# Attention slots regrouped: dense products in even slots, value products in odd ones, and the maxima moved in two transfers a half by ScalarE

### Which function is being tuned?

```python
# 16 batches of 256 tokens, 256 features, 16 heads of 16; t is the condition (16 x 64)
def _ada_rmsnorm(x, t, gamma_w, beta_w):
    return (t @ gamma_w.T)[:, None, :] * _rmsnorm(x) + (t @ beta_w.T)[:, None, :]
def _attention(x, W_q, W_k, W_v, W_o):
    q = split(x @ W_q.T)
    k = split(x @ W_k.T)
    v = split(x @ W_v.T)
    attn = jax.nn.softmax(scale * jnp.einsum('bnqd,bnkd->bnqk', q, k), axis=-1)
    o = jnp.einsum('bnqk,bnkd->bnqd', attn, v)
    return o.transpose(0, 2, 1, 3).reshape(b, l, dm) @ W_o.T
x = x + (t @ attn_alpha_w.T)[:, None, :] * _attention(_ada_rmsnorm(x, ...), W_q, W_k, W_v, W_o)
n = _ada_rmsnorm(x, t, ffn_gamma_w, ffn_beta_w)
x = x + (t @ ffn_alpha_w.T)[:, None, :] * (silu(n @ gate_w.T) * (n @ hidden_w.T) @ out_w.T + out_b)
# then a layer norm of x with weight and bias, plus tanh(t @ lin_w.T + lin_b), scaled and shifted again
```

### Which lines change?

Three things change together. In TensorE's stream the value product moves to the odd slots (with that of the last group now in slot 1), and the dense products and transposes move to the even ones: the V product from slot 1 to 0, the transposes of tokens from 0 to 2, those of the values from 3 to 2, the second query product and the transposes of the normed values from 5 to 4, the second key product and the output product from 7 to 6. The maxima of a half leave in two transfers instead of four, and ScalarE issues them instead of SyncE, between its exponential and its copy of a value product; for this the maxima are written twice ahead of the transpose and one VectorE operation turns the doubled rows into high and low parts. ScalarE's copies no longer wait for the split of the maxima; TensorE waits for it instead ahead of two of the value products.

```diff
...
@@ -99,8 +99,10 @@
         qs = [sb(f"qs{p}", [P, SLOTS, L], f32r) for p in range(2)]
         ks = [sb(f"ks{p}", [P, SLOTS, L], f32r) for p in range(2)]
         v = [sb(f"v{p}", [P, TT, HEADS, 2 * DH]) for p in range(2)]
-        neg_max = sb("neg_max", [P, HALVES, 2, HS, TT])
-        nmt = [sb(f"nmt{n}", [HROWS, 2, P], f32r) for n in range(HALVES)]
+        neg_max = sb("neg_max", [P, HALVES, 2, 2, HS, TT])
+        nmt = [sb(f"nmt{n}", [HROWS, P], f32r) for n in range(HALVES)]
+        max_hi = sb("max_hi", [HROWS, P], f32r)
+        low_rows = sb("low_rows", [HROWS, 1])
         prob = sb("prob", [P, RING, TT, L])
         pv_sb = sb("pv_sb", [P, 2, NG, L])
         rec = sb("rec", [P, TT, HEADS])
...
@@ -283,14 +286,6 @@
                     wait(sp, st_ready[HS * half + HS - 1], b - 1)
                     apart(sp)
-            def load_maxima(half, b, par):
-
-                wait(sp, m_split[half], b + 1)
-                for e in range(2):
-                    for part in range(2):
-                        row = STK * e + ROWS + part
-                        sp.dma_start(plain(qs[par][row:row + 1, HS * half:HS * (half + 1), :]).rearrange("o s (t q) -> o (s t) q", q=P),
-                                     plain(nmt[half][HS * TT * e:HS * TT * (e + 1), part, :])).then_inc(m_in[half][par], 16)
             def step(i, p):
                 q = 1 - p
@@ -298,8 +293,6 @@
                     stacks_free(1, i + 1)
                     gather(0, qs, q_out, 1, i + 1, q)
                     gather(1, ks, k_out, 1, i + 1, q)
-                if has(i):
-                    load_maxima(1, i, p)
                 if isinstance(i, int) and i == 0:
                     sp.wait_ge(crow_st, 16)
@@ -327,8 +320,6 @@
                     if isinstance(i, int) and i == -2:
                         gather(0, qs, q_out, 1, i + 2, p)
                         gather(1, ks, k_out, 1, i + 2, p)
-                if has(i + 1):
-                    load_maxima(0, i + 1, q)
                 if has(i + 3):
                     if has(i + 1):
@@ -508,9 +499,17 @@
                 sc.activation(prob[:, k:k + 2, :, :].rearrange("p k t q -> p (k t q)"), st[:].rearrange("p e n -> p (e n)"),
                               ACT.Exp, scale=SCALE).then_inc(exp_done[u], 1)
-            def copy_pv(grp, b, par, split, n):
-
-                wait(act, split, n)
+            def load_maxima(half, b, par):
+
+                wait(act, m_split[half], b + 1)
+                wait(act, st_ready[HS * half + HS - 1], b - 1)
+                for e in range(2):
+                    row = STK * e + ROWS
+                    act.dma_start(plain(qs[par][row:row + 2, HS * half:HS * (half + 1), :]).rearrange("o s q -> o (s q)"),
+                                 plain(nmt[half][2 * HS * TT * e:2 * HS * TT * (e + 1), :])).then_inc(m_in[half][par], 16)
+
+            def copy_pv(grp, b, par):
+
                 wait(act, pv_ready[grp], b + 1)
                 sc.activation(pv_sb[:, par, grp, :], acc, ACT.Copy).then_inc(pv_done[grp], 1)
@@ -520,19 +519,20 @@
                     if has(i):
                         exponentials(u, i)
                     if u == 1:
+                        if has(i):
+                            load_maxima(1, i, p)
                         if has(i - 1):
-
-                            copy_pv(NG - 1, i - 1, q, m_split[1], i + 1 if has(i) else i)
-                        if has_norm(i + 3):
-                            normed(g_b, 2 if isinstance(i, int) and i + 3 >= B else 0, norm_batch(i + 3), i + 3)
-                    if u == 2 and has(i + 1):
-                        wait(act, v_ready, i + 2)
-                        if isinstance(i, int) and i == -1:
-                            act.wait_ge(v_ones, 2)
-                        sc.activation(v[q][:, :, :, 0:DH], g_a[:].rearrange("p (t h d) -> p t h d", t=TT, h=HEADS),
-                                      ACT.Copy).then_inc(v_done, 1)
+                            copy_pv(NG - 1, i - 1, q)
+                        if has(i + 1):
+                            wait(act, v_ready, i + 2)
+                            if isinstance(i, int) and i == -1:
+                                act.wait_ge(v_ones, 2)
+                            sc.activation(v[q][:, :, :, 0:DH], g_a[:].rearrange("p (t h d) -> p t h d", t=TT, h=HEADS),
+                                          ACT.Copy).then_inc(v_done, 1)
+                    if u == 2 and has_norm(i + 3):
+                        normed(g_b, 2 if isinstance(i, int) and i + 3 >= B else 0, norm_batch(i + 3), i + 3)
                     if u == 3 and has(i):
-                        copy_pv(0, i, p, m_split[1], i + 1)
+                        copy_pv(0, i, p)
                     if u == 4:
                         if has(i + 4):
                             wait_dma(act, x_in, i + 4, p, 1)
@@ -546,9 +546,10 @@
                         act.wait_ge(cond_sum, 1)
                         sc.activation(row_tmp[1], row_tmp[0], ACT.Tanh).then_inc(cond_tanh, 1)
                     if u == 5:
+                        if has(i + 1):
+                            load_maxima(0, i + 1, q)
                         if has(i):
-
-                            copy_pv(1, i, p, m_split[0], i + 2 if has(i + 1) else i + 1)
+                            copy_pv(1, i, p)
                         if has(i - 1):
                             wait(act, ot_ready, i)
                             sc.activation(ot[:, 0, :, :], g_c[:].rearrange("p (m q) -> p m q", m=KT), ACT.Copy).then_inc(ot_hi, 1)
...
@@ -647,15 +650,21 @@
             def maxima(u, b):
                 wait(dve, mx_ready[u], b + 1)
-                ve.reduce_max(neg_max[:, u // HS, :, u % HS, :], mx[:].rearrange("p e (t k) -> p e t k", t=TT),
+                ve.reduce_max(neg_max[:, u // HS, :, 0, u % HS, :], mx[:].rearrange("p e (t k) -> p e t k", t=TT),
                               AX.X, negate=True).then_inc(max_done[u], 1)
+            def repeat_maxima(half, b):
+
+                for u in range(HS * half, HS * half + HS):
+                    wait(dve, max_done[u], b + 1)
+                ve.tensor_copy(neg_max[:, half, :, 1, :, :], neg_max[:, half, :, 0, :, :]).then_inc(max_twice[half], 1)
+
             def split_maxima(half, b):
                 wait(dve, mt_ready[half], b + 1)
-                ve.tensor_copy(nmt[half][:, 0, :], max_t).then_inc(m_hi[half], 1)
+                ve.tensor_copy(max_hi[:], max_t).then_inc(m_hi[half], 1)
                 wait(dve, m_hi[half], b + 1)
-                ve.tensor_tensor(nmt[half][:, 1, :], max_t, plain(nmt[half][:, 0, :]), ALU.subtract).then_inc(m_split[half], 1)
+                ve.scalar_tensor_tensor(nmt[half][:], plain(max_hi[:]), low_rows[:, 0:1], max_t, ALU.mult, ALU.add).then_inc(m_split[half], 1)
             def low_part(dst, src, hi, done, n):
...
@@ -693,16 +702,17 @@
                         low_part(qn, g_b, q_hi, q_split, i + 4)
                     if has(i + 1):
                         maxima(u, i + 1)
+                        if u % HS == HS - 1:
+                            repeat_maxima(u // HS, i + 1)
                     if u == 0:
+                        if has(i):
+                            split_maxima(1, i)
                         if has(i - 2):
                             add_up(i - 2, p)
-                        if has(i):
-                            split_maxima(1, i)
-                    if u == 4:
-                        if has(i - 1):
-                            divide(1, g_a, i)
-                        if has(i + 1):
-                            split_maxima(0, i + 1)
+                    if u == 3 and has(i - 1):
+                        divide(1, g_a, i)
+                    if u == 4 and has(i + 1):
+                        split_maxima(0, i + 1)
                     if u == 7 and has(i + 3):
                         low_part(kn, g_a, k_hi, k_split, i + 4)
                 if isinstance(i, int) and i == -FRONT:
@@ -826,8 +836,8 @@
                                lambda r, k: w_attn[:, w, r, k, :], KT)
             def transposed_maxima(half, b):
-                wait(pe, max_done[HS * half + HS - 1], b + 1)
-                te.transpose(max_t, neg_max[:, half, :, :, :].rearrange("p e s t -> p (e s t)"), ident[:]).then_inc(mt_ready[half], 1)
+                wait(pe, max_twice[half], b + 1)
+                te.transpose(max_t, neg_max[:, half].rearrange("p e a s t -> p (e a s t)"), ident[:]).then_inc(mt_ready[half], 1)
             def transposed_values(t, dst, i, par):
@@ -842,9 +852,21 @@
                 if u == 0:
                     if has(i):
-                        if not has(i - 1):
+                        if has(i - 1):
+                            wait(pe, pv_done[NG - 2], i)
+                        else:
                             wait(pe, m_split[0], i + 1)
                         transposed_maxima(1, i)
+                    if has(i + 1):
+                        if has(i + 2):
```

(76 more changed lines are left out.)

### What does the profiler show before the change?

The page is one execution under the profiler, slowest core; times in us unless marked ns, Lnnn a source line. Parts: engine busy times, 40 slices in busy tenths (PEclk is TensorE's granted clock), DMA queues, the critical chain, the costliest instruction groups (busy, mean ns, idle before and its releaser), DMA issues.

```text
span 636.5 us, 14901 instructions
## 1 busy us (share of the span) xinstructions
PE 595.9 (94%) x5542; PEld 515.4 (81%) x5542; DVE 438.0 (69%) x775; ACT 334.9 (53%) x720; POOL 298.5 (47%) x371
## 2 busy tenths in 40 slices
PE   8877899999999999999989899999999999999994
PEld 7665677667677777677656799999999999999993
DVE  7675667777778777777762366676666767667665
ACT  3225666666676766676665244444444444444431
POOL 6222143342343342443320366676766666776653
PEclk9778999999999999999999899999999999999998
DMA  6956867678677668767501001111111100111110
GB/s 161 277 171 157 219 175 216 175 185 239 197 196 210 184 182 230 210 179 204 131 11 68 1 2 43 43 42 41 41 41 41 39 20 26 38 41 41 42 42 33
DMA packets 40556, 73.12 MB, mean 115 GB/s; under 512 B 5544, under 2 KB 18472, under 8 KB 40520
## 3 DMA queue, kind: packets, MB, share of 16 engines
q1 hardware_dynamic: 40520, 72.64, 40.6%
HBM read 42.60 MB, written 29.43 MB: 113 GB/s over the span
## 4 chain that ended last, share of the span: by engine, by line
PE 65%; SPq 12%; DMA 10%; DVE 4%; issue 4%; ACT 3%; POOL 1%; POOLq 0%; DVEq 0%; ACTq 0%
PE mx L780 14%; PE st L780 14%; PE g L780 14%; DMA qs<-nmt 8%; PE pv L780 7%; PE pv L1007 5%; PE st L991 5%; SPq L277 5%; SPq L292 5%; PE mx L951 3%; DVE kn L663 2%; ACT kn L568 1%; SPq L269 1%; DMA w_stage<-in_attn_w 1%; PE g L894 1%
## 5 line engine op out<-in xcount | busy, mean ns | idle before, releaser
L650 DVE TENSOR_REDUCE neg_max<-mx 128x4 f32<-128x1024 f32 x128 | 156.6, 1223 | 69.9 <-PE mx L951 69.6
L508 ACT ACTIVATE prob<-st 128x1024 f32<-128x1024 f32 x128 | 131.3, 1026 | 98.8 <-PE st L991 95.9
L442 POOL TENSOR_TENSOR qs<-prob,qs 128x256 fp32r<-128x256 f32 x128 | 101.4, 793 | 81.3 <-ACT qs L580 79.4
L780 PE MATMUL st<-xn,w_ffn 128*128 128x256 f32 x768 | 100.8, 281 | 0.0
L780 PE MATMUL mx<-xn,w_ffn 128*128 128x256 f32 x768 | 100.1, 280 | 0.0
L780 PEld LDWEIGHTS mx<-xn,w_ffn 128*128 128x128 f32 x768 | 94.0, 189 | 0.4 <-issue 0.4
L780 PEld LDWEIGHTS st<-xn,w_ffn 128*128 128x128 f32 x768 | 93.7, 188 | 0.0
L991 PE MATMUL st<-qs,ks 64*128 64x256 f32 x512 | 65.1, 333 | 18.4 <-DMA qs<-nmt 15.6
L991 PEld LDWEIGHTS st<-qs,ks 64*128 64x128 f32 x512 | 38.6, 186 | 43.8 <-DMA qs<-nmt 19.2
L780 PE MATMUL pv<-w_ffn,qs 128*128 128x256 f32 x384 | 66.3, 281 | 4.0 <-POOL qs L442 3.9
L1007 PE MATMUL pv<-prob,v 128*32 128x256 f32 x1024 | 69.4, 389 | 0.0
(11 more groups left out here) (88 smaller groups left out, 884.1 us busy)
## 6 DMA issues: line engine op xcount, KB each, us to landing
qs<-qk_scratch SPq DMA_DIRECT2D x64, 192.0 KB, 4.4
ks<-qk_scratch SPq DMA_DIRECT2D x64, 192.0 KB, 5.1
qk_scratch<-qn SPq DMA_DIRECT2D x16, 512.0 KB, 2.8
qk_scratch<-kn SPq DMA_DIRECT2D x16, 512.0 KB, 2.8
crow<-cond_rows SPq DMA_DIRECT2D x16, 384.0 KB, 3.7
x_sb<-in_x SPq DMA_DIRECT2D x16, 256.0 KB, 3.9
qk_scratch<-qn SPq DMA_DIRECT2D x16, 256.0 KB, 3.0
qk_scratch<-kn SPq DMA_DIRECT2D x16, 256.0 KB, 3.5
```

What stands on the lines that cost most here:

```text
L442: gp.tensor_tensor(h_lo[:, j, :], h_full[:, j, :], plain(h_hi[:, j, :]), ALU.subtract).then_inc(hl_done[j], 1)
L508: sc.activation(prob[:, k:k + 2, :, :].rearrange("p k t q -> p (k t q)"), st[:].rearrange("p e n -> p (e n)"), ACT.Exp, scale=SCALE).then_ ...
L650: ve.reduce_max(neg_max[:, u // HS, :, u % HS, :], mx[:].rearrange("p e (t k) -> p e t k", t=TT), AX.X, negate=True).then_inc(max_done[u], 1)
L780: op = te.matmul(out, lhs(l, k), rhs(r, k), start=start and k == 0 and n == 0, stop=stop and k == tiles - 1 and n == 2)
```

### What were the times without the change?

| what | value |
|---|---|
| median of three runs | 636.22 us |
| the profiled execution: time, span | 638.27 us, 636.5 us |
| mean granted TensorE clock of it | 0.976 of full speed |
| busy: TensorE, VectorE, ScalarE, GpSimd | 94%, 69%, 53%, 47% |
| window 174 to 230 us (56 us): TensorE, VectorE, ScalarE busy | 53.97, 42.90, 38.84 us |
| window 330 to 636 us (second phase): TensorE busy | 291.98 us |
| one step in mid-phase, slot 4 to slot 4 (192.49 to 211.20 us) | 18.71 us |
| exponential of a slot (ScalarE), one | 1026 ns |
| maxima of a slot (VectorE), one | 1223 ns |

### Faster or slower?

Run time went up by 3.5%.

The changed kernel takes 662.81 us (median of four runs, 659.73 to 664.07), against 638.2 us before beside it: a ratio of 1.0346 (95% interval 1.0292 to 1.040). That is slower, and outside the range of 625 to 660 us.

A forecast was written before the change was run, and what follows sets the result against it. TensorE was taken to set the first phase's pace, the second unchanged. -15 us (maxima's wait), +12 (keys) and +3 to +24 (ScalarE's issues) gave 0 to +21, likeliest +7: 643 us, range 625 to 660.

The forecast's parts named there:

- The maxima's wait would mostly go (-15 us): First phase, softmax scores on TensorE: most of the wait for the maxima's DMA, about 0.9 us a step, goes; 15 us gained.
- A new wait of the V product for the keys, 0.8 us a step, 12 us in all: Slot 0: V product waits for the keys' low part, a 1.7 us path; TensorE stands about 0.8 us a step, +12 us.
- ScalarE's issues would cost 0.2 to 1.2 us a step, and 0.4 us ahead of the output product, +3 to +24 us: Slots 1 and 2: TensorE waits behind ScalarE's two DMA issues and copies; slot 6 adds 0.4 us if they block; +3 to +24.
- the low end: ScalarE's DMA issues run while an exponential does: 0.2 us a step of waiting, +3 us.
- the high end: ScalarE's DMA issues block it: 1.2 us a step, and 0.4 us more before slot 6's output product, +24 us.
- the fear: In slots 1 and 2, DMA issues block ScalarE and TensorE waits for its copies: 1.2 us a step.
- the loss of the keys: Slot 0: TensorE stands about 0.8 us a step as the V product waits for the keys' low part, +12 us.
- +7 us: Whole kernel: the likeliest net change, put between 0 us at best and +21 us at worst, giving 643 us.
- a gain of 15 us: First phase: the softmax scores' wait for the maxima's DMA, about 15 us over 16 steps, removed; all that can be gained.
- The 623 us: Whole kernel, strongest way to the other side: key path ready earlier, ScalarE's issues free, only the removed wait counts.
- worst case, +21 us: Whole kernel: -15 for the maxima's wait, +12 for the keys, +24 if issues block ScalarE.

### Why was the prediction wrong?

The main cause of the 24 us is the order of the slots, the eight parts (0 to 7) of a step in TensorE's stream. The key product now comes in slot 6, and slot 7 is short (1.71 us against 2.93), so the keys' copy and low part end 1.70 us into slot 0 instead of 0.15, and the V product now waits for them there. That stops TensorE, and it sends the gathers of keys and queries out later: the first of the second half's leaves 2.89 us into a step instead of 1.45 (means of the 11 middle steps, batch 1 to batch 12 of the 16). Slot 4 needs these gathers, and the maxima that move with them, and begins 1.09 us later; the whole step is 1.04 us longer.

These runs show it. With only the keys' copy and low part moved ahead of slot 7's exponential and maxima, the kernel took 648.24 us (ratio to before 1.014 instead of 1.035), and its 11 middle steps were as long as before the change (212.1 and 212.6 us). With only the output product put back in slot 7, which makes that slot long again, they took 214.8 us instead of 224.0, though the kernel as a whole took 657.49 us. With the early keys and SyncE's loads held back until the maxima had landed, it took 641.54 us beside 641.36 us for the kernel before: in total nothing was left of the loss. With the slots nearly alone (maxima from SyncE in four transfers as before the change, only their doubling kept) it took 670.17 us, ratio 1.049; the new transfers alone, in the old slots, made 648.68 us, ratio 1.014. So the slots cost more than the whole change, and in them the new transfers give a part back.

- **The maxima's wait would mostly go (-15 us): this step failed.** The prediction said that two issues instead of four, with no gathers of SyncE ahead of them, remove most of it, and it left the gathers themselves where they were. From 60 us to the end of the phase the wait went from 11.9 to 15.4 us. The lag that the transfers cause did shrink: before, the max scores of slot 4 (those of the next batch, whose maxima are taken) began 1.02 us after the last key gather of their half had landed, and now 0.36 us, about the 0.34 us of the softmax scores ahead of them. But that gather landed 10.38 us into a step instead of 8.50, for it was issued 1.43 us later and took 5.71 us instead of 5.25 (with SyncE's loads held 5.25 again). So slot 4 now waits for the gathers, whatever becomes of the maxima. The number of transfers has a part: in the new slots the wait was 21.3 us over the phase with four from SyncE and 16.9 with two. The queue has almost none: with two from SyncE slot 4 began 10.35 us into the step, with two from ScalarE 10.27. The Trainium skill says so in "Trainium Kernel Development and Optimization", section "Key Constraints": DMAs from SyncE, ScalarE and GpSimd run on the same 16 engines and interleave, and issuing from several of them saves only issue time. By that rule, the trace agrees: 15.4 and 16.9 us of waiting from the two queues.
- **A new wait of the V product for the keys, 0.8 us a step, 12 us in all: right in kind, half as large again as measured.** It is 8.0 us in 13 waits, 0.62 us each. The links were the ones named: a copy of the value product, a copy of the keys (0.60 us) and a subtraction (0.70 us) against two score products and a transpose. That the same late keys also move the gathers was not in the sum.
- **ScalarE's issues would cost 0.2 to 1.2 us a step, and 0.4 us ahead of the output product, +3 to +24 us: the low end was right, the high end far off for the new slots.** Its two issues take 1.27 us but run beside the exponential ahead of them, and the next copy began 0.20 us behind its value product, against 0.07 where no issue stands ahead. TensorE waited 1.5 us in all for exponentials (1.7 before) and 0.2 us for copies of value products from 60 us to the end of the phase. With four transfers from ScalarE the fear came true: it idled 1.69 us a time, and the kernel took 692.58 us.
- **Missing from the sum: the ends of the phase.** From batch 12 to the last slot the changed kernel takes 6.5 us longer. 3.5 us of it is the output product in slot 6 waiting for the normed values' low part: ScalarE copies these behind a value product's copy, and that value product now comes in the same slot 5, where before it came in slot 4. The start is 1.9 us longer, with a wait of 8.2 us for normed tokens from GpSimd (0.9 before) and without the 3.7 us for the first maxima. With the output product back in slot 7 the wait for the low part was gone, but that kernel lost 8.8 us at its start, in its last steps and behind the phase, where TensorE had a lower granted clock in places (0.66 of full speed from 320 to 325 us).

So the forecast had the loss of the keys and left it at +7 us, because it set a gain of 15 us against it that never came. (The 623 us that it gives for the removed wait alone is 621 by its own sum.) Its worst case, +21 us, was nearly the result, but that is luck, for the sum is a different one: +11.4 us in the middle steps, +6.5 at the end, +1.9 at the start, and +1.6 in the second phase.

What remains in the kernel with early keys and held loads is read from one profile: 206.3 us in the 11 middle steps, 6.3 us less than before, and 6.2 us more ahead of them and 3.6 us more behind. A part of the longer start is the clock: TensorE was granted 0.66 of full speed from 50 to 72 us, and before the change 0.92 from 45 to 66, and was busy 19.7 us with 156 matrix instructions there, against 16.7 with 157. The rest of it stays open. Holding the loads was not tried in the kernel before, so the 641.54 us show that the loss can be made up, and not that each part of it was undone.

The lines for the gathers and slot 4 of one middle step are, before and then after. The second of the two key gathers was issued at 205.64 and at 214.85 us, and the last figure of the second line is its time to landing, so it had landed at 210.5 and at 220.6 us:

```profile
205.12 0.95 SPq L277 DMA_DIRECT2D ks<-qk_scratch  x2
ks<-qk_scratch SPq DMA_DIRECT2D x1, 192.0 KB, 4.9
211.20 0.50 PE L991 MATMUL st<-qs,ks 64*128 64x256 f32 x4 [0.52 <-DMA qs<-nmt]
211.54 0.40 PE L951 MATMUL mx<-ks,qs 48*128 48x256 f32 x4
```

```profile
214.33 1.22 SPq L280 DMA_DIRECT2D ks<-qk_scratch  x2
ks<-qk_scratch SPq DMA_DIRECT2D x1, 192.0 KB, 5.7
220.63 0.50 PE L1006 MATMUL st<-qs,ks 64*128 64x256 f32 x4 [1.44 <-DMA qs<-nmt]
220.98 0.40 PE L966 MATMUL mx<-ks,qs 48*128 48x256 f32 x4
```

### What carries over to other kernels?

When a profile says that a wait was ended by a DMA, ask what that DMA moved behind, and what else the work that waits needs: here 16 KB of maxima landed with the 768 KB of gathers that the same slot needs, and bringing the maxima closer behind them (1.02 to 0.36 us) gained nothing, as the gathers themselves landed 1.88 us later in the step. Before work is regrouped into long and short slots, follow each path that has to pass the short slot (here PSUM to ScalarE to VectorE and back to TensorE, 1.7 us), see what TensorE has to do meanwhile, and which transfers start at its end. Two DMA issues beside a long instruction of the same engine were nearly free here where they began with it (1.27 us beside an exponential of 1.02 us); four were not (2.61 us), nor were two in the old slots, where most began 0.25 to 0.40 us into the exponential and left ScalarE idle for 0.62 to 0.75 us: there the scores waited 10.7 us for exponentials over the phase, against 2.4 before.

### What did the runs show of the hardware?

- A small transfer that stood among large ones did not get past them on another queue: the 16 KB that ScalarE issued from 214.12 to 215.39 us had landed only at 220.60 us, 5.82 us behind the second of its two issues, about when the gathers issued on SyncE's queue had.
- An issue of the maxima took 0.62 to 0.64 us (medians) on ScalarE's queue and on SyncE's, whether it moved 4 KB (0.627 and 0.635) or 8 KB (0.622 and 0.617): halving the number of issues halved the time, and doubling the bytes cost none.
- With the output product back in slot 7, TensorE was busy for 3.28 us of the 5 us from 315 to 320 us, and the granted clock of the following 5 us was 0.66 of full speed, a mean between its two levels (2.4 and 1.2 GHz); from 306 to 342 us of the kernel before it was 1.00. It is no simple rule: the changed kernel was busy for 2.89 and 3.80 us in the two stretches from 320 to 330 us and kept 1.00. The clock is a part of why that run gained 5 us instead of the 16 forecast.
